# Six stage buffers in place of four, three places for split slabs in place of four, and sums of weight slabs kept in two blocks of rows

## The diff under test

There are six stage buffers instead of four, and three places for split slabs instead of four; both split and join are placed two slabs ahead in place of three. The first block of rows now stores only the sums of the products M2, M1 and M7; M5 and M6 are joined from their pairs in the first and again in the second block, and stored in the second. The store of a slab is issued after the load two slabs later, in place of one. In VectorE's stream, the join of a slab by VectorE now comes after the split of the slab before it and after the split of the next activation tile, and the start is reordered to suit.

```diff
-RAWS = 4
-SLABS = 4
+RAWS = 6
+SLABS = 3
 TILES = 4
 SUMS = 2
-AHEAD = 3
+AHEAD = 2
...
+SAVED = (("M2", "M1", "M7"), ("M5", "M6"))
...
-    first_save, saves_by = {}, [[0] * RAWS for _ in range(2)]
+    first_save, saves_by = {}, [[0] * RAWS for _ in range(blocks + 1)]
...
-        from_kept[g] = b > 0 and key in first_save
+        from_kept[g] = first_save.get(key, (blocks, 0))[0] < b
...
-            first_save[key] = len(first_save)
-            slot = raw_no[g][0] % RAWS
-            saves[slot] += 1
-            save_no[g] = saves[slot]
-            saves_by[1][slot] = saves[slot]
+            if m in SAVED[b]:
+                first_save[key] = (b, len(first_save))
+                slot = raw_no[g][0] % RAWS
+                saves[slot] += 1
+                save_no[g] = saves[slot]
+                saves_by[b + 1][slot] = saves[slot]
...
-                if la is L1 and (i, s) == (0, 0) and b == 1:
+                if la is L1 and (i, s) == (0, 0) and 0 < b <= len(SAVED):
                     for slot in range(RAWS):
                         sp.wait_ge(kept_stored[slot], 16 * saves_by[b][slot])
...
-                if g >= 1 and g - 1 in save_no:
-                    save(g - 1)
+                if g >= 2 and g - 2 in save_no:
+                    save(g - 2)
...
             split_tile(1)
-            split_slab(2)
             split_tile(2)
...
-            split_slab(0)
             multiply_feature(0, 0, 0)
             multiply_feature(0, 0, 1)
             add_feature(0, 0, 0)
             add_feature(0, 0, 1)
             join_tile(0)
+            split_slab(0)
+            split_tile(0)
             multiply_feature(0, 0, 2)
             multiply_feature(0, 0, 3)
-            split_tile(0)
             add_feature(0, 0, 2)
             add_feature(0, 0, 3)
             join_tile(1)
-            split_slab(1)
             split_tile(1)
...
-                if k % la.steps == 0:
-                    g = slab_of(n) + AHEAD
-                    if g in join_no and join_no[g][0] == "dve":
-                        join_slab(dve, nc.vector, g)
-                    if g - 1 in split_no:
-                        split_slab(g - 1)
+                g = slab_of(n) + AHEAD
+                if k % la.steps == 0 and g - 1 in split_no:
+                    split_slab(g - 1)
                 if n + 2 < len(order_of_tiles):
                     split_tile(n + 2)
+                if k % la.steps == 0 and g in join_no and join_no[g][0] == "dve":
+                    join_slab(dve, nc.vector, g)
                 beside(b, la, m, k)
```

More of the change, by code:

```diff
@@ L270, in load @@
                 m = la.order[i]
-                at_kept = [kept[first_save[la.index, m, s]]] if from_kept[g] else []
+                at_kept = [kept[first_save[la.index, m, s][1]]] if from_kept[g] else []
                 for q, source in zip(raw_no[g], at_kept or [w_slabs[at] for at in raw_slabs(la, m, s)]):
@@ L288, in save @@
                 sp.wait_ge(w_joined[by], count)
-                sp.dma_start(kept[first_save[la.index, la.order[i], s]], stage[:, slot, :])\
+                sp.dma_start(kept[first_save[la.index, la.order[i], s][1]], stage[:, slot, :])\
                     .then_inc(kept_stored[slot], 16)
```

## The program it belongs to

```python
xw = x @ cross_w
h = x * xw[:, None] + cross_b + x
h = relu(h @ W1.T + b1)   # 512 -> 2048
h = relu(h @ W2.T + b2)   # 2048 -> 2048
h = relu(h @ W3.T + b3)   # 2048 -> 1024
h = relu(h @ W4.T + b4)   # 1024 -> 512
return h @ Wo.T + bo      # 512 -> 1
```

## Baseline

| | |
|---|---|
| time, median of 3 runs | 2470.88 us (2468.71 to 2471.63) |
| the profiled execution: its time, its span | 2470.12 us, 2468.3 us |
| TensorE matmul busy | 2349.8 us (95%), 10208 matmuls |
| VectorE busy | 1632.2 us (66%) |
| ScalarE busy | 1032.0 us (42%) |
| GpSimd busy | 80.5 us (3%) |
| mean granted TensorE clock | 0.985 |
| DMA | 305.90 MB, 124 GB/s over the span |
| load of a raw slab: count, issue to landing | 284, median 3.7 us |
| load of a kept slab | 210, median 3.2 us |
| store of a joined slab | 70, median 6.1 us |

### One profiled run, no edit

The page is one execution under the profiler, slowest core; times in us unless marked ns, Lnnn a source line. Parts: engine busy times, 40 slices in busy tenths (PEclk is TensorE's granted clock), DMA queues, the critical chain, the costliest instruction groups (busy, mean ns, idle before and its releaser), DMA issues.

```text
span 2468.3 us, 27142 instructions
## 1 busy us (share of the span) xinstructions
PE 2349.8 (95%) x10208; PEld 1930.5 (78%) x10208; DVE 1632.2 (66%) x2120; ACT 1032.0 (42%) x1433; POOL 80.5 (3%) x35
## 2 busy tenths in 40 slices
PE   5996987799899999999999999999999999999999
PEld 4785775577688888888888888888888888888887
DVE  6944655578969446566977645656896935556685
ACT  3432322244355433235455442335446433324444
POOL 2200000022300000000000000000000000000000
PEclk9998998899999999999999999999999999999999
DMA  5556556666632322333232322233232322323221
GB/s 188 193 161 192 178 179 190 194 231 203 229 105 94 102 94 97 100 120 103 94 103 87 105 100 94 93 131 102 90 100 96 100 99 93 100 94 102 94 94 35
DMA packets 82660, 305.90 MB, mean 124 GB/s; under 512 B 9306, under 2 KB 9306, under 8 KB 81506
## 3 DMA queue, kind: packets, MB, share of 16 engines
q1 hardware_dynamic: 82530, 304.17, 37.8%
HBM read 267.42 MB, written 36.72 MB: 123 GB/s over the span
## 4 chain that ended last, share of the span: by engine, by line
PE 75%; DMA 11%; DVE 9%; issue 2%; POOL 1%; SPq 1%; ACT 0%; DVEq 0%; POOLq 0%; ACTq 0%
PE bank L715 25%; PE bank L716 25%; PE bank L717 25%; DMA stage<-w_slabs 10%; DVE w L427 3%; DVE t_lo L449 1%; DVE stage L254 1%; DMA kept<-stage 1%; DVE joined L438 1%; POOL stage L254 1%; SPq L282 1%; ACT w L331 0%; DVE odd L465 0%; DVE odd L497 0%; DMA odd<-x 0%
## 5 line engine op out<-in xcount | busy, mean ns | idle before, releaser
L715 PE MATMUL bank<-t_hi,w 128*128 128x512 f32 x3392 | 1333.7, 393 | 100.6 <-DVE t_lo L449 49.0
L716 PE MATMUL bank<-t_lo,w 128*128 128x512 f32 x3392 | 1329.0, 392 | 0.0
L717 PE MATMUL bank<-t_hi,w 128*128 128x512 f32 x3392 | 1328.2, 392 | 0.0
L715 PEld LDWEIGHTS bank<-t_hi,w 128*128 128x128 f32 x3392 | 642.4, 189 | 249.3 <-issue 66.5
L427 DVE TENSOR_TENSOR w<-stage,w 128x1024 fp32r<-128x1024 f32 x424 | 524.4, 1237 | 442.9 <-ACT w L331 442.8
L717 PEld LDWEIGHTS bank<-t_hi,w 128*128 128x128 f32 x3392 | 642.4, 189 | 134.9
L716 PEld LDWEIGHTS bank<-t_lo,w 128*128 128x128 f32 x3392 | 643.0, 190 | 133.1
L331 ACT ACTIVATE w<-stage 128x1024 fp32r<-128x1024 f32 x424 | 444.0, 1048 | 280.8 <-DVE stage L254 167.1
L345 ACT ACTIVATE t_hi<-joined 128x512 fp32r<-128x512 f32 x360 | 227.0, 632 | 794.7 <-PE bank L717 520.6
L449 DVE TENSOR_TENSOR t_lo<-joined,t_hi 128x512 fp32r<-128x512 f32 x360 | 263.7, 733 | 14.9 <-ACT t_hi L345 14.9
L345 ACT ACTIVATE t_hi<-odd 128x512 fp32r<-128x512 f32 x128 | 80.6, 630 | 241.1 <-PE bank L717 241.1
(11 more groups left out here) (43 smaller groups left out, 667.4 us busy)
## 6 DMA issues: line engine op xcount, KB each, us to landing
stage<-w_slabs SPq DMA_DIRECT2D x284, 512.0 KB, 3.7
stage<-kept SPq DMA_DIRECT2D x210, 512.0 KB, 3.2
kept<-stage SPq DMA_DIRECT2D x70, 512.0 KB, 6.1
odd<-x SPq DMA_DIRECT2D x8, 1024.0 KB, 7.8
out<-odd SPq DMA_DIRECT2D x8, 2.0 KB
cols<-columns SPq DMA_DIRECT2D x1, 28.0 KB, 1.7
bias_out<-out_bias SPq DMA_DIRECT2D x1, 0.0 KB
```

Source lines behind the costliest of these rows:

```text
L715: nc.tensor.matmul(to, wh, hi, start=k == 0 and not on, stop=False, skip_group_check=on)
L716: nc.tensor.matmul(to, wh, lo, start=False, stop=False, skip_group_check=on)
L717: done = nc.tensor.matmul(to, wl, hi, start=False, stop=end, skip_group_check=on)
```

## Expected

TensorE was taken to bound the steady state at 5.43 us a slab, with a serial chain losing 106 us in the first block. 2471 - 100 + 20 = about 2390 us; predicted 2388 us, range 2355 to 2435.

## Measured

New time over old: 0.9652, so faster.

The changed kernel takes 2384.72 us (median of 4 runs, 2383.96 to 2387.42) against 2471.26 us before (median of 4 runs); the ratio is 0.9652, with a 95% interval of 0.9635 to 0.9669, so 86.5 us are gone. The profiled execution has a span of 2382.4 us and a mean granted TensorE clock of 0.997 (0.985 before).

A forecast was written before the change was run, and what follows sets the result against it.

The forecast's parts named there:

- the gain: First block of rows: 80 to 95 of the 106 us lost come back; with the start before 100 us, 100 in all.
- the costs: Charges against the gain: 10 us for transfers near their limit and 10 us for the split's shorter lead, 20 us.
- a serial chain of load, join and split: First block: join 1.23, split 1.15, load 5.33 us, with issue 8.1 a slab; should leave the critical path.
- the chain's sum: First block: about 40 paired slabs at 2.7 us too long make 108 us, said to agree with 106 lost.
- the loop of a saved slab: Store 6.1, load 5.3, join 1.2 us spread over three slabs: about 4.2 us, under TensorE's 5.43.
- For the transfers: A saved pair needs 290 GB/s, DMA share rising from 0.66 to about 0.85, near the limit: 10 us charged.
- the shorter lead of the split: Split one slab less ahead, VectorE full in third block's first layer: up to 4 us in each of three blocks, 10 charged.
- The strongest way to the other side: Transfers hold at 225 GB/s: 70 saved slabs take 7.0 us each, 109 us lost, time 2484 us; slower given 0.08.

## Looking back

### Why the prediction was right

The forecast was 2388 us, between 2355 and 2435, and the kernel took 2384.72 us. That the size came out so closely is luck: the gain was put at 100 us and measured 89, the costs at 20 us and measured about 4, and the two errors nearly cancel.

**The cause of the gain was named rightly, and it is the buffers.** The prediction said that with four stage buffers the first block of rows runs a serial chain of load, join and split, 8.1 us a slab where TensorE needs 5.43, and that six buffers and the new order of VectorE's work end it. The time did come from the first block: 76 us between 100 and 660 us (80 to 95 forecast) and 13 us before that, by the count of matmuls against the 4.42 per us that TensorE does in the later blocks. The kernel before with six buffers, three places for split slabs and two slabs ahead, and nothing else of the change, took 0.9565 of the time before (0.9544 to 0.9586), 107 us less; the new order alone, with four buffers, gave 47 us (0.9811). The two were told as one step; either breaks the chain by itself, and the buffers, with the places and the lead that were fitted to them, are enough to give more than the whole change.

That the chain's sum agreed with the loss, 40 slabs at 2.7 us too long for 106 us, is in part chance. VectorE joins its 40 slabs from 135 to 512 us, and there the kernel before lost 85 us; another 21 us were lost from 512 to 660 us, in the third layer, where GpSimd joins (columns: window, then us and count of TensorE's matmuls, its weight loads, VectorE, ScalarE, GpSimd, then granted clock, DMA share, GB/s):

```profile
135.00:512.00 377.00, 312.46 (x1292) 251.47 (x1292) 198.54 (x239) 109.53 (x145) 0.00 (x0) 0.92 0.59 190
512.00:660.00 148.00, 132.77 (x561) 106.35 (x560) 123.51 (x139) 61.42 (x89) 49.40 (x19) 0.98 0.62 206
```

**The step that failed is the loop of a saved slab.** The prediction spread store, load and join (6.1, 5.3 and 1.2 us) over the three slabs that six buffers hold, 4.2 us a slab, and so left stores out of the path. The trace shows one store after the other at 7.3 us a slab from 295 to 381 us, 18 us of TensorE's time lost between 300 and 400. The wait that was overlooked lies in SyncE's stream: a load must wait for the store of three slabs back, and the next store is issued only behind that load, and it is the store of two slabs back, so the next one in line. A store of 6.1 us and about 1 us of waits and issue make a round, and each round passes one slab. With the store issued one load earlier, as it was before the change, a round passes two, and the kernel took 0.957 of the time before (0.9554 to 0.9586) in place of 0.9652; issued ahead of the load, which makes the same order of transfers, it took 0.9572. So moving the store one load later, a part of this change, costs it about 20 us, and 86.5 us are what is left of some 107.

**Spreading the sums over two blocks pays where stores are chained.** The prediction had no gain for it. With the late store, all sums stored in the first block gave 0.9706 (0.9676 to 0.9736) against 0.9652. Once the store is issued one load later as before, no gain is seen: with the sums in two blocks and VectorE's new order 0.957, with neither 0.9565, intervals that overlap. No run there changes one of the two alone, so a gain of one and a loss of the other that cancel are not ruled out.

**Both costs were set too high: 20 us charged, about 4 measured.** For the transfers 10 us were charged, since a saved pair needs 290 GB/s and the windows read before the change showed 225 at most. With the buffers changed and nothing else the kernel ran at 289 GB/s and a DMA share of 0.81 from 300 to 400 us with TensorE busy for the whole window, so the demand is met; the estimate of a share of 0.85 was near. In the second block, where 28 pairs are joined again, 1487 matmuls from 860 to 1200 us against 1502 before are 3.4 us. They are lost after 1100 us (428 matmuls in 100 us, 443 in each of the two windows before), and the chain of waits there goes through one join by GpSimd of 12.42 us (mean 3.46), not through a rate of transfers:

```profile
1131.81 12.42 POOL L258 TENSOR_TENSOR stage<-stage 128x1024 f32<-128x1024 f32 x1 [4.13 <-DMA stage<-w_slabs]
```

For the shorter lead of the split 10 us were charged: in the third block's first layer VectorE is busy for 29.5 of 30 us, and TensorE for 29.8, and from 1200 to 1800 us it does 2645 matmuls against 2648 before, so less than 1 us is lost.

**The strongest way to the other side did not happen, though its symptom did.** By it, transfers would hold at 225 GB/s, 7.0 us for each saved slab, and the kernel would take 2484 us. The changed kernel does show 7.3 us a slab and 228 GB/s from 300 to 400 us. The number fits and the cause doesn't: with only the store's place in the queue changed, the same window ran at 281 and 282 GB/s and lost no time. A rate seen while a chain sets the pace is the rate of the chain, not a limit of the transfers. The kernel before showed as much over a short stretch, 421 GB/s for 10 us:

```profile
500.00:510.00 10.00, 10.00 (x46) 8.28 (x45) 9.54 (x14) 5.29 (x8) 0.00 (x0) 1.00 1.02 421
```

The Trainium skill, in "DMA: Bandwidth & Descriptors", section "Specifications", puts the limit at about 358 GB/s for HBM and one core; the 289 GB/s over 100 us lie below it, and the 421 GB/s of these 10 us don't: over so short a stretch the trace doesn't agree with it.

### What to carry to other kernels

When a ring is made deeper, follow each wait through the issuing queue too, not just through the buffers: for every load, find the completion it waits for, and then ask which transfer stands behind it in the same queue. If that one is the next of the same kind, the two form a chain of full latencies. In this kernel the number of slabs that pass in one round is the distance of the wait less the delay of the store: with four buffers a load waited for the store two slabs back and a store went out one load later, one slab a round (2471 us, or 2425 us with VectorE's new order); with six buffers and two loads three less two, still one a round (2385 us); with six buffers and one load three less one, two a round (2367 us). The change made the ring one slab deeper and moved the store one load back, and so kept the chain. And a change of several parts deserves a run with the largest part alone, since a smaller part may be taking some of its gain back.

### What the runs showed of the hardware that was not expected

A store's time to landing depends on how closely it follows the loads. The same 70 stores of 512 KB have a median of 6.1 us in the kernel before and after, and 4.4 us in the kernel before with only the buffers, places and lead changed, while a kept slab of the same size is loaded in 3.2 us in all three. In the changed kernel 68 of the 70 stores are issued within 2 us of the transfer before them. In the changed kernel with the store issued one load earlier, 18 are, with a median of 5.3 us, and the 28 that are issued 4 us or more behind it have a median of 3.0 us. The Trainium skill, in "DMA: Bandwidth & Descriptors", section "Anatomy of one DMA", fits a transfer from GpSimd's queue as 2.0 us and the bytes at 436 GB/s, by which 512 KB would be an estimated 3.2 us; the kept loads, from SyncE's queue, agree, the stores issued 4 us or more behind a load come near it with 3.0 us, and the stores close behind loads take 5.3 to 6.1 us.

VectorE and GpSimd slow each other. Between 515 and 535 us of the changed kernel, with GpSimd joining slabs, some of VectorE's operations with both inputs in SBUF take four times as long as their neighbours of the same shape. VectorE, then GpSimd (start us, us, instruction):

```profile
518.59 2.89 DVE L452 TENSOR_TENSOR t_lo<-joined,t_hi 128x512 fp32r<-128x512 f32 x1
...
522.61 0.68 DVE L452 TENSOR_TENSOR t_lo<-joined,t_hi 128x512 fp32r<-128x512 f32 x1
...
531.12 2.67 DVE L441 TENSOR_TENSOR joined<-even 128x512 f32<-128x512 f32 x1
533.71 2.87 DVE L452 TENSOR_TENSOR t_lo<-joined,t_hi 128x512 fp32r<-128x512 f32 x1
```

```profile
517.98 2.95 POOL L258 TENSOR_TENSOR stage<-stage 128x1024 f32<-128x1024 f32 x1 [4.59 <-DMA stage<-w_slabs]
525.17 10.86 POOL L258 TENSOR_TENSOR stage<-stage 128x1024 f32<-128x1024 f32 x2 [4.24 <-DMA stage<-w_slabs]
```

VectorE's 2.89 us lie beside GpSimd's first join, and GpSimd's two joins, 10.86 us, beside VectorE's run of operations. A join by GpSimd has a mean of 3.46 us over the changed kernel and 2.67 us before. Over the whole changed kernel 28 of VectorE's 128x512 operations take more than 1.5 us; all 28 have both inputs in SBUF and overlap a join by GpSimd. The reverse doesn't hold: 100 others that overlap a join took less than 1.5 us. The Trainium skill, in "GPSIMD Engine Reference", section "Key points", says that the two engines share their SBUF interfaces and contend when VectorE has two inputs in SBUF; the trace agrees with it by these durations. This stretch is the second place where the first block still loses time, 11 us between 500 and 600 us. Ten of the slow operations start there; at 0.69 us each they would have taken 19.5 us less (an estimate), on an engine that is busy for 98.6 of the 100 us. That the sharing causes those 11 us was not tested: no run took GpSimd's joins away.
